# A decoder layer on one core: the order of TensorE's work at the end of each turn over a pair of heads

**Trace summary.** How to read it: one execution, slowest core, us unless ns; L and a number is a source line. 1 busy time by engine, 2 the same in 40 slices (tenths; PEclk the granted TensorE clock), 3 DMA queues, 4 the chain that set the end, 5 groups by cost and what they waited for, 6 DMA issues and landing times. The chain is left out here.

```text
span 585.5 us, 11197 instructions
## 1 busy us (share of the span) xinstructions
PE 556.8 (95%) x3404; PEld 380.3 (65%) x3404; DVE 451.2 (77%) x1611; ACT 362.8 (62%) x936; POOL 255.8 (44%) x378
## 2 busy tenths in 40 slices
PE   7999979999999999999999989999989999999995
PEld 6666755656665666666566656666656777877674
DVE  2899899999679999769999856558667658487543
ACT  3775777778888888887888878777761031311201
POOL 2667746443562444364353455668840111102102
PEclk9999999999999999999999999999998999999999
DMA  8200100000000000000000000011000000000000
GB/s 280 122 1 1 74 36 2 1 1 2 2 2 2 1 2 2 2 0 2 2 2 2 0 3 1 1 36 58 17 2 1 1 0 20 1 0 19 1 18 18
DMA packets 6202, 10.73 MB, mean 18 GB/s; under 512 B 841, under 2 KB 3433, under 8 KB 5890
## 3 DMA queue, kind: packets, MB, share of 16 engines
q1 hardware_dynamic: 6146, 10.05, 5.0%
HBM read 7.43 MB, written 2.62 MB: 17 GB/s over the span
## 5 line engine op out<-in xcount | busy, mean ns | idle before, releaser
L739 ACT ACTIVATE prob<-neg,low 128x384 f32<-128x384 f32 (+3 forms) x256 | 140.8, 555 | 20.6 <-DVE low L1409 20.6
L1367 DVE MATCH_REPLACE8 work<-best,work 128x131 f32<-128x131 f32 (+1 forms) x208 | 97.5, 480 | 0.0
L1359 DVE MAX8 best<-work 128x8 f32<-128x131 f32 (+1 forms) x208 | 88.9, 483 | 5.6 <-POOL work L447 4.8
L961 PE MATMUL bank<-ident,prob 128*128 128x128 f32 x640 | 86.2, 273 | 4.3 <-ACT prob L739 3.4
L744 ACT COPY probT<-bank 128x512 f32<-128x512 f32 x160 | 87.1, 586 | 3.0 <-PE bank L961 3.0
L429 POOL TENSOR_TENSOR qkl<-qk,qkh 128x512 fp32r<-128x512 f32 x64 | 82.3, 1286 | 11.8 <-POOLq L395 11.1
L961 PEld LDWEIGHTS bank<-ident,prob 128*128 128x128 f32 x640 | 73.5, 140 | 19.2 <-issue 7.2
L464 POOL CAST qkh<-qk 128x512 fp32r<-128x512 f32 x64 | 39.5, 616 | 98.3 <-ACT qk L679 98.3
L940 PE MATMUL bank<-probT,VP 128*64 128x128 f32 (+3 forms) x512 | 76.0, 439 | 0.0
L1409 DVE CUSTOM_DVE_ANT_0 neg<-bank,room 128x512 f32<-128x512 f32 (+3 forms) x128 | 56.0, 484 | 21.7 <-PE bank L928 21.6
L1409 DVE CUSTOM_DVE_ANT_0 neg<-bank,bias 128x512 f32<-128x512 f32 (+3 forms) x128 | 55.6, 482 | 12.0 <-PE bank L928 11.8
(11 more groups left out here) (220 smaller groups left out, 1126.9 us busy)
## 6 DMA issues: line engine op xcount, KB each, us to landing
w<-in_w SPq DMA_DIRECT2D x1, 2048.0 KB
parts<-probT SPq DMA_DIRECT2D x6, 256.0 KB, 2.0
qk<-parts SPq DMA_DIRECT2D x6, 256.0 KB, 2.6
x<-in_x SPq DMA_DIRECT2D x4, 256.0 KB, 6.2
w_in<-in_w_in SPq DMA_DIRECT2D x1, 1024.0 KB, 5.6
out<-bias SPq DMA_DIRECT2D x3, 256.0 KB, 2.3
w_proj<-in_w_proj SPq DMA_DIRECT2D x1, 512.0 KB
w_in<-in_w_v SPq DMA_DIRECT2D x1, 512.0 KB
```

The lines of the kernel that those rows point to most:

```text
L739: activation(tile(prob[h], t), tile(neg[h], t), ACT.Exp, scale=-1.0, bias=low[h][:, t:t + 1], accum_out=total[:, t, h:h + 1]).then_inc(exp ...
L961: ins = nc.tensor.transpose(to[:, first + (t - k) * P:first + (t - k + 1) * P], prob[h][:, QOFF[t] + k * P:QOFF[t] + (k + 1) * P], ident[: ...
L1359: v.max(best[:, t, :], row).then_inc(pick_own[t], 1)
L1367: v.match_replace(row, best[:, t, :], row, MARK).then_inc(pick_own[t], 1)
```

**Old kernel.**

| | before |
|---|---|
| median of 3 runs | 588.5 us (588.39 to 589.98) |
| the profiled execution's own time | 587.21 us |
| span of the profiled execution | 585.5 us |
| TensorE matmul (PE) busy | 556.8 us, 95% |
| VectorE (DVE) busy | 451.2 us, 77% |
| ScalarE (ACT) busy | 362.8 us, 62% |
| GpSimd (POOL) busy | 255.8 us, 44% |
| granted TensorE clock, mean | 0.995 |

**Task.**

```python
qkv = layernorm(x) @ W_attn.T + b_attn          # q, k, v: 4 batches, 16 heads, 512 x 64
att = einsum('bhqd,bhkd->bhqk', q, k) / sqrt(64)
att = where(causal, att, -inf) - FF[:, None]    # FF from head 0 of att
att = where(keep[:, None], att, -inf)           # keep: the 102 smallest FF of a row, and the diagonal
y = softmax(att) @ v
x = x + y.reshape(B, T, 1024) @ W_proj.T + b_proj
```

**Change tried.** The parts of q and k are numbered two to a pair, q even and k odd. The mid-turn projection of turn p was part 2p + 4 and becomes 2p + 5, the k of pair p + 2; the one at the end was 2p + 5 and becomes 2p + 6, the q of pair p + 3. Part 4 is made ahead of the loop. The end of a turn was projection, third score step, output product, value group. It becomes third score step, projection, value group, output product, and the value group is written to bank 5, which `values` uses, after VectorE has read that bank. The first pair's third score step moves from bank 7 to bank 4.

```diff
         def part_of(g):
-            return 4 + g
+            return 5 + g
-        FIRST_BANKS = ((0, 1), (2, 5), (6, 7))
+        FIRST_BANKS = ((0, 1), (2, 5), (6, 4))
...
             def split_qk(j):
                 else:
                     pool.wait_ge(part_back[part], 16 * ((j - LOOP_PARTS) // 2 + 1))
+                    pool.wait_ge(score_mm, 3 * (j // 2 - 1))
...
             fill_weights(PAIRS - 1, last_w_ready)
+            fill_weights(2)
             split_qk(2)
             split_qk(3)
...
             add_ff(0, 2)
-            fill_weights(2)
             pool.wait_ge(marked, 2)
             fill_work(1)
+            split_qk(4)
             for g in range(HEADS):
...
-                    if g % 2 and (part_of(g) + 1) // 2 < PAIRS - KEPT_PARTS // 2:
+                    if g % 2 == 0 and (part_of(g) + 1) // 2 < PAIRS - KEPT_PARTS // 2:
                         fill_weights((part_of(g) + 1) // 2)
...
             keep_part(5)
-            exps(0, *FIRST_ORDER)
+            exps(0, *FIRST_ORDER[:NT])
+            qk_part(4)
+            exps(0, *FIRST_ORDER[NT:])
...
-                    v_evac(p + NT, 7)
+                    v_evac(p + NT, 5)
...
             def values(p):
-                pe.wait_ge(v_read, NT * (half + 1))
+                pe.wait_ge(v_read, max(NT * (half + 1), min(p + NT, GROUPS)))
...
             def transpose_probs(p, h):
                 if h:
                     pe.wait_ge(tr_read, 5 * p + 2)
+                elif p == 0:
+                    pe.wait_ge(neg_ready, 2 * NT)
...
             def spread_inverse(p):
                 else:
-                    pe.wait_ge(v_read, min(p + NT, GROUPS))
+                    pe.wait_ge(ib_read, p)
...
             pe.wait_ge(qk_read, 4)
+            pe.wait_ge(part_copied, KEPT_PARTS)
             scores(0, 2)
-            pe.wait_ge(part_copied, KEPT_PARTS)
+            project(4)
             pe.wait_ge(prune_over, 1)
...
                 if part_of(2 * p) < LOOP_PARTS:
-                    pe.wait_ge(v_read, min(max(p + NT, FIRST_GROUPS), GROUPS))
+                    pe.wait_ge(qk_read, part_of(2 * p))
                     project(part_of(2 * p))
...
-                if part_of(2 * p + 1) < LOOP_PARTS:
-                    pe.wait_ge(ib_read, p + 1)
-                    project(part_of(2 * p + 1))
                 if 2 * p == NEXT_ROWS:
                     pe.wait_ge(side_read, side_done(NEXT_ROWS) + 1)
                 if ahead:
                     scores(p + 1, 2)
+                if part_of(2 * p + 1) < LOOP_PARTS:
+                    pe.wait_ge(ib_read, p + 1)
+                    project(part_of(2 * p + 1))
+                if FIRST_GROUPS <= p + NT < GROUPS:
+                    pe.wait_ge(y_ready, p + 1)
+                    value_group(p + NT, 5)
                 project_out(p)
-                if FIRST_GROUPS <= p + NT < GROUPS:
-                    if part_of(2 * p + 1) < LOOP_PARTS:
-                        pe.wait_ge(qk_read, part_of(2 * p + 1) + 1)
-                    else:
-                        pe.wait_ge(ib_read, p + 1)
-                    value_group(p + NT, 7)
```

**Predicted.** The prediction took TensorE to bind the kernel in the loop over head pairs. Its terms, -2.4 - 0.8 + 0.8 + 2.4 = 0, gave 588.5 us, range 584.5 to 592.5.

**Effect.** New time over old: 1.0198, so slower.

| | before | after |
|---|---|---|
| median of 6 runs each | 588.62 us (588.39 to 590.56) | 600.9 us (596.99 to 603.73) |
| ratio | | 1.0198 (95% interval 1.0165 to 1.0231) |
| the profiled execution's own time | 587.21 us | 603.51 us |
| span of the profiled execution | 585.5 us | 601.8 us |
| PE busy | 556.8 us, 95% | 564.2 us, 94% |

The kernel became about 2% slower. The runs after fall into two groups, three near 603.5 us with a mean granted clock of 0.978 (the profile is of these) and three near 597.5 us with 0.988.

What follows compares the result with a forecast made beforehand.

Steps and rivals of the forecast that it cites:

- one place in each of the three later batches: GpSimd splits the late projection before adding penalties and repeating inverses, once per later batch; up to 0.8 us each, +2.4 us.
- the three waits for the inverses: TensorE waits already there for GpSimd's repeated inverses, longest 1.6 us; each can grow by 0.8 us.
- The gain of the order: Turn's end on TensorE: fp32r pieces together, one type switch and back saved; 0.1 us over 24 turns, -2.4 us.
- ScalarE reads the q projection 0.88 us later: Turn's end: read about 0.88 us later, partly absorbed by 0.53 us idle; exponentials move from near 237.85 to about 238.05.
- The first four turns: Turns without value group, where transposes already wait for the exponentials: 0.2 us longer each, +0.8 us.
- The projection moved ahead of the loop: One projection moves to where TensorE waits for the pruning, ahead of the loop: -0.8 us.
- The way to slower that was named: Late read holds exponentials 0.25 us past TensorE in all 26 turns projecting both halves: 6.5 us, giving 595 us; slower 0.28.

**Why the prediction was wrong.**

The forecast was no change, 588.5 us with a range up to 592.5 us; measured were 600.9 us against 588.62, a ratio of 1.0198.

**Main cause.** The q half is now made for the pair three ahead, and the buffers that it goes into are still read by the scores of the next pair. For the last three q parts, which come from DRAM, the change therefore lets GpSimd wait until TensorE's third score step is done (2.90 us in turns 26 and 27, 4.11 us in turn 28), and in turns 27 and 28 an inverse square root of a layer norm is queued behind that split. Through VectorE this becomes two waits of 2.2 us on TensorE, and behind each the granted clock falls to 0.50, the 1.2 GHz level: turns 27 to 30 take 38.23 us instead of 30.55. With only those three splits moved back in GpSimd's queue the kernel took 593.24 us, and with only the two waits put into the kernel before it went from 588.71 to 595.57 us. The rest of the loss goes with the same queue and the other q parts: with every q split placed behind the next turn's inverses the kernel took 583.95 us, 0.8% faster than before the change.

**The step that failed: what stands on GpSimd behind the late split.** The prediction counted one place in each of the three later batches (the penalties and the inverses), 3 x 0.8 = 2.4 us, and took the three waits for the inverses that it saw for these. Only the first, at turn 23, was of that kind; the other two lay at turns 25 and 26, in the last batch, where GpSimd also adds biases and splits the expert weights. They grew from 1.61, 0.63 and 0.62 us to 2.05, 1.33 and 1.31 us, and two new ones of 0.5 us came at turns 7 and 15; so the size of one step (0.4 to 0.7 us against 0.8) was nearly right. Left out were the parked parts, the last six of q and k, and the wait that the diff adds for them. Before, GpSimd could split such a part as soon as it came to it; now it waits for TensorE there, and the prediction put this at nothing. VectorE had the variances ready at 403.4, but GpSimd began on them at 406.57, directly behind the split that had waited until 404.54; before the change it began 0.3 us after they were ready. The Trainium skill's page "TensorE: Matmul & The Clock Gate", section "Architectural detail: the array is 16× 32×32, not 1× 128×128", says that ScalarE and VectorE take their instructions strictly first in, first out, and GpSimd does so in each of its Q7 cores. The traces agree.

**The clock was not in the sum at all.** From the inverses of turn 23 to those of turn 24 it took 12.87 us after and 11.12 us before, with no wait in between: the granted clock was 0.55 and 0.60 from 350 to 354 us, behind the 2.05 us wait, and the 16 products with the values took 3.91 us instead of 2.37. With only the three late q splits moved, the same stretch behind the same wait took 11.25 us, with no fall of the clock. From turn 28 to 29 and from 29 to 30, behind the two waits for VectorE, 2.1 and 1.0 us were lost in the same way (14.61 us less the 10.32 before and less the second wait of 2.22, and 11.30 less 10.30). So of the 7.68 us lost in turns 27 to 30 the two waits themselves are 4.40.

**The gain of the order, estimated at 0.1 us a turn, was there and was spent.** The products in fp32r closed up: up to the output product the end of the turn shrank enough to save 0.2 us (2.38 us, and 0.86 us for that product in a turn where nothing waits behind it, against 3.44). But ScalarE reads the q projection 0.88 us later, as forecast, and the transposes wait for the exponentials behind it: 3.49 us in all. Turns with pruning became 0.09 us shorter (11.32 to 11.23), those without it 0.12 us longer (11.12 to 11.24).

**The first four turns were forecast 0.2 us longer and were 0.07 to 0.09 us shorter**, 11.24 against 11.31: the wait for the exponentials rose (from 1.4 to 3.2 us in total from 90 to 150 us), but the waits for VectorE's scores, 0.9 us there, went.

**The projection moved ahead of the loop** was sized about right (0.8 us): the stretch from the inverses of turn 26 to those of turn 27, which now has one projection less, took 10.34 us instead of 11.01. Ahead of the loop the move cost nothing that the traces show: TensorE is 1.6 us late already at 17 us, in unchanged code, and 1.51 us late in turn 0.

**The way to slower that was named**, late exponentials costing 0.25 us in all turns, was not it.

**What stays open.** 1.5 of the 16.3 us between the two spans are there by 17 us and 2.87 lie behind turn 30, in code that the change leaves alone; there the clock fell at 12 to 16, 456 to 463 and 564 to 569 us, and the trace before has in place of these one fall, at 442 to 448 us. Of the runs near 597.5 us, which had a higher mean clock, there is no trace. The span with every q split behind the inverses is 6.3 us shorter than that of the kernel before. Of these, 3.36 lie in turns 22 to 27, where the waits for the inverses went, 1.34 in turns 0 to 22, and 1.78 behind turn 30, where the trace lacks the fall at 442 to 448 us. The medians differ by 4.8 us at nearly the same mean clock (0.991 and 0.992). What the old order on TensorE would take with its splits moved in the same way was not tried.

**What to carry to other kernels.**

When an operand is made earlier, ask when its buffer is free, and what stands in the same queue behind the instruction that must now wait for it: an engine with 44% busy time set the pace here, because a 2 us split with a new wait stood ahead of a 1 us operation that two other engines needed. Move the early, patient work behind the urgent work in the queue before judging the new order; the same order on TensorE was 2% slower with the one queue and 0.8% faster with the other. Read each wait that a diff adds as a cost, also in a branch that few turns take.

**What the runs showed of the hardware.**

A wait of about 2 us on TensorE can cost nearly twice its length. In the trace after, each of the three waits of 2.05, 2.18 and 2.22 us from 300 to 440 us was followed by some 3 to 4 us at a lower granted clock (0.50 in the worst stretches), and in the kernel before with the two waits added on GpSimd, TensorE's waits of 2.12 and 2.17 us were as well. But it is not a rule. With only the three late q splits moved back in GpSimd's queue, the wait of 2.05 us came at the same place, and the clock stayed at 1.00. First the kernel after the change, then that one; the third figure from the end is again the granted clock:

```profile
349.33 0.66 PE L995 MATMUL bank<-ident,inv_cols 128*128 128x128 f32 x4 [2.05 <-POOL inv_cols L455]
350.00:352.00 2.00, 2.00 (x8) 0.72 (x8) 0.00 (x0) 1.98 (x5) 1.27 (x1) 0.55 0.01 4
```

```profile
349.03 0.65 PE L999 MATMUL bank<-ident,inv_cols 128*128 128x128 f32 x4 [2.05 <-POOL inv_cols L455]
350.00:352.00 2.00, 2.00 (x16) 0.99 (x16) 0.00 (x0) 2.00 (x5) 1.00 (x1) 1.00 0.02 4
```

Before the change a wait of 2.80 us at 82.85 us was followed by no fall either, and with the waits added a 2.79 us wait at the same place was (0.62 and 0.53 from 84 to 88 us). And after the change the clock was at 0.50 from 456 to 462 us, though the longest wait marked from 440 us on is short:

```profile
PE bank L965 <- ACT probT L746: 0.9, 1, 0.9
```
